# The first microseconds of a vision tower: the order of the first transfers and products, and two subtractions on another engine

## The diff under test

The transfers of block (0,0) are issued alone by SyncE, which waits for their landing before it issues the others; block (1,0) moves ahead of the late weights. ScalarE rounds block (0,0) before it issues the transfers of `wkv` and two small arrays. TensorE takes the products of block (0,0) in another order: high by high for both halves, then high by low, then low by high. VectorE makes `w_lo` ahead of the small remainder of the weights. GpSimd subtracts for blocks (0,2) and (1,0), and VectorE no longer does.

```diff
--- before.py
+++ after.py
@@ -367,11 +367,15 @@
             def row(n, done):
                 sp.dma_start(rows[n][:, :], a[n].rearrange("(o c) -> o c", o=1).broadcast_to([P, C])).then_inc(done, 16)
 
-            for j in range(NB):
-                load(0, j)
+            load(0, 0)
+
+            sp.wait_ge(raw_in[0], RAW)
+            load(0, 1)
+            load(0, 2)
             weight(gwkv, "ga_wkv", class_in)
             row("ga_ln_kv_g", class_in)
             weight(router, "w_router", class_in)
+            load(1, 0)
             weight(wq, "la_wq", late_in)
             weight(gwq, "ga_wq", late_in)
             for t, n in ((proj, "la_proj_w"), (mod_w, "mod_w"), (gproj, "ga_proj_w")):
@@ -381,9 +385,8 @@
 
             sp.dma_start(patch[:, 0:C], a["cls_tok"].rearrange("o t c -> (o t) c").broadcast_to([P, C]))\
                 .then_inc(tok_row_in, 16)
-            for g in (1, 2):
-                for j in range(NB):
-                    load(g, j)
+            for g, j in ((1, 1), (1, 2), (2, 0), (2, 1), (2, 2)):
+                load(g, j)
             sp.wait_ge(tok_row_made, 2)
             sp.dma_start(scratch_img[:, 0:TOK:TOK - 1, :], patch[:, :].unsqueeze(1).broadcast_to([P, 2, CW]))\
                 .then_inc(patch_out, 16)
@@ -454,11 +457,12 @@
             n += 2 + E
             assert n == MASKS
 
-            def split_lo(g, j):
+            def split_lo(g, j, begun=None):
 
                 c, n = BLKS[j]
 
-                begun = 2 * (NB * g + j - NB - 2)
+                if begun is None:
+                    begun = 2 * (NB * g + j - NB)
                 pool.wait_ge(lo_made, NB * g + j)
                 pool.wait_ge(hi_made, 2 * NB * g + 2 * j + 1)
                 pool.tensor_tensor(x_lo[:, 0:KFULL, c:c + n], x_raw[:, 0:KFULL, c:c + n],
@@ -472,7 +476,8 @@
                                   x_hi[END_LO:P, KFULL + 1, c:c + n].bitcast(F32), ALU.subtract).then_inc(lo_made, 1)
 
 
-            pool.wait_ge(lo_made, NB + 2)
+            split_lo(0, 2, begun=0)
+            split_lo(1, 0, begun=2)
             split_lo(1, 2)
 
 
@@ -647,12 +652,13 @@
                 if nxt:
                     front_keys(g + 1)
 
+            split_hi(0, 0)
             act.dma_start(col_vectors[:, :, :], a["cols"]).then_inc(fold_in, 16)
             act.dma_start(wkv[:, :, :], mpn(a["la_wkv"])).then_inc(fold_in, 16)
             act.dma_start(rows["la_ln_kv_g"][:, :],
                           a["la_ln_kv_g"].rearrange("(o c) -> o c", o=1).broadcast_to([P, C])).then_inc(fold_in, 16)
-            for j in range(NB):
-                split_hi(0, j)
+            split_hi(0, 1)
+            split_hi(0, 2)
             for n in range(4):
                 conv_move(0, 0, n)
             split_hi(1, 0)
@@ -1056,9 +1062,32 @@
                 return last
 
 
-            pe.wait_ge(w_split, W_SPLIT)
+            def conv_first():
+
+                c, w = BLKS[0]
+
+                def mm(m, wt, xt, k, start=False, stop=False):
+                    return pe.matmul(ps[:, m, 0:w], wt[:, k, P * m:P * m + P], xt[:, k, c:c + w], start=start, stop=stop)
+
+                pe.wait_ge(w_split, 1)
+                pe.wait_ge(hi_made, 1)
+                for m in range(2):
+                    for k in range(KFULL):
+                        mm(m, w_hi, x_hi, k, start=(k == 0))
+                pe.wait_ge(w_split, W_SPLIT - 2)
+                for m in range(2):
+                    for k in range(KFULL):
+                        mm(m, w_lo, x_hi, k)
+                pe.wait_ge(w_split, W_SPLIT)
+                pe.wait_ge(lo_made, 1)
+                for m in range(2):
+                    for k in range(KFULL):
+                        mm(m, w_hi, x_lo, k)
+                    mm(m, w_hi, x_hi, KFULL)
+                    mm(m, w_hi, x_hi, KFULL + 1, stop=True).then_inc(conv_done, 1)
+
+            conv_first()
             pe.wait_ge(masks_made, MASKS)
-            conv_part(0, 0, NPR)
             pe.wait_ge(fold_in, 48)
             turn_keys(0, wkv)
             value_bias(0, wkv, "la_ln_kv_b")
@@ -1066,7 +1095,7 @@
                 last = pe.matmul(ps[:, 5, 0:1], mean_ones[:, :], cols["class_emb"][:, m:m + 1],
                                  start=(m == 0), stop=(m == 1))
             last.then_inc(pre, 1)
-            conv_part(0, NPR, NPR)
+            conv_part(0, 2 * NPR, 6)
             pe.wait_ge(class_in, 48)
             turn_keys(1, gwkv)
             value_bias(1, gwkv, "ga_ln_kv_b")
@@ -1075,10 +1104,10 @@
             last.then_inc(pre, 1)
             pe.wait_ge(pre_v, WV_SCALED)
             value_means(0, wv_fold)
-            conv_part(0, 2 * NPR, 6)
+            conv_part(0, 2 * NPR + 6, 6)
             pe.wait_ge(pre_v, GWV_SCALED)
             value_means(1, gwv_fold)
-            conv_part(0, 2 * NPR + 6, 3 * NPR - 12)
+            conv_part(0, 2 * NPR + 12, 3 * NPR - 18)
             pe.wait_ge(pre_v, SQ_DONE)
             for m in range(2):
                 last = pe.matmul(ps[:, 7, 1:2], mean_ones[:, :], small[:, 4 + m:5 + m], start=(m == 0), stop=(m == 1))
@@ -1291,16 +1320,18 @@
             for k0, k1 in ((0, KFULL), (KFULL, KCH + 1)):
                 dve.tensor_copy(w_hi[:, k0:k1, :], w_conv[:, k0:k1, :]).then_inc(w_split, 1)
             dve.wait_ge(w_split, 2)
+            dve.tensor_tensor(w_lo[:, :, :], w_conv[:, 0:KFULL, :], w_hi[:, 0:KFULL, :].bitcast(F32), ALU.subtract)\
+                .then_inc(w_split, 1)
 
             dve.tensor_tensor(w_hi[:, KFULL + 1, :], w_conv[:, KFULL + 1, :], w_hi[:, KFULL + 1, :].bitcast(F32),
                               ALU.subtract).then_inc(w_split, 1)
-            dve.tensor_tensor(w_lo[:, :, :], w_conv[:, 0:KFULL, :], w_hi[:, 0:KFULL, :].bitcast(F32), ALU.subtract)\
-                .then_inc(w_split, 1)
-            dve.wait_ge(w_split, 3)
+            dve.wait_ge(w_split, 4)
             dve.tensor_tensor(w_hi[:, KFULL + 1, :], w_hi[:, KFULL + 1, :].bitcast(F32),
                               w_hi[:, KCH, :].bitcast(F32), ALU.add).then_inc(w_split, 1)
             def split_lo(g, j):
                 c, n = BLKS[j]
+                if g >= 1:
+                    dve.wait_ge(lo_made, NB * g + j)
                 dve.wait_ge(hi_made, 2 * NB * g + 2 * j + 1)
                 dve.tensor_tensor(x_lo[:, 0:KFULL, c:c + n], x_raw[:, 0:KFULL, c:c + n],
                                   x_hi[:, 0:KFULL, c:c + n].bitcast(F32), ALU.subtract)
@@ -1336,7 +1367,6 @@
             scale_values(wkv, wv_fold, "la_ln_kv_g")
             assert made == WV_SCALED
             split_lo(0, 1)
-            split_lo(0, 2)
             dve.wait_ge(class_in, 48)
             scale_values(gwkv, gwv_fold, "ga_ln_kv_g")
             assert made == GWV_SCALED
@@ -1635,7 +1665,6 @@
                     front(g + 1, beside_front)
 
             class_norm()
-            split_lo(1, 0)
             for i in range(4, 2 * NB):
                 window_sums(0, 0, i)
             front(0, lambda: split_lo(1, 1))
```

## What the kernel has to compute

```
pe = conv_general_dilated(pixel_values, conv_w, (14, 14), 'VALID')     # 128 x 256 x 12 x 12
red = grid.mean(axis=(3, 5))                                           # mean of each 3 x 3 window
q  = layernorm(red) @ la_wq;  k, v = layernorm(win) @ la_wkv
local_out = red + softmax(q k) v @ la_proj_w + la_proj_b
... global attention of one class query over local_out; patch_out = local_out @ mod_w + mod_b
h = concat(cls_tok, patch_out, cls_out)
h = h + attention(layernorm(h))
h = h + mixture_of_experts(layernorm(h))
```

## The kernel as it stood

| | before |
|---|---|
| measured time, median of 3 | 753.88 us |
| profiled execution, its span | 754.39 us, 752.9 us |
| TensorE busy | 673.3 us (89%) |
| VectorE, ScalarE, GpSimd busy | 499.9, 377.6, 282.1 us |
| TensorE busy in 0 to 85 us | 55.31 us |
| DMA share and rate, 5 to 10 us | 1.10, 277 GB/s |
| DMA share and rate, 35 to 40 us | 1.07, 246 GB/s |
| DMA share and rate, 45 to 55 us | 0.59, 157 GB/s |
| block (1,0): rounding by ScalarE starts | 40.99 us |

### Profiler output for the unedited kernel

One profiled execution on the slowest core, in us unless ns is written; L12 is line 12 of the kernel. 1 busy time (PEld: TensorE's weight loads), 2 busy tenths in 40 slices (PEclk: granted clock), 3 DMA queues, 4 the chain that ended last, 5 costly groups with the idle time before them and its releaser, 6 DMA issues.

```text
span 752.9 us, 15840 instructions
## 1 busy us (share of the span) xinstructions
PE 673.3 (89%) x5229; PEld 620.8 (82%) x5229; DVE 499.9 (66%) x1620; ACT 377.6 (50%) x785; POOL 282.1 (37%) x197
## 2 busy tenths in 40 slices
PE   0968999999999999999999999999996686179998
PEld 0967899999999999999999999999985554078877
DVE  3776676868677686866868676685784557861156
ACT  1343555555656555555555556555343433673343
POOL 2012544653556455365644536564001301340000
PEclk9999999999999999999999999999999779579999
DMA  9973072442616334271533517150040108300012
GB/s 246 239 176 114 1 201 75 127 127 69 188 26 176 83 112 133 62 192 36 162 99 96 138 57 195 52 145 9 1 118 13 32 0 240 96 1 1 0 44 84
DMA packets 56649, 74.67 MB, mean 99 GB/s; under 512 B 5203, under 2 KB 54055, under 8 KB 56615
## 3 DMA queue, kind: packets, MB, share of 16 engines
q1 hardware_dynamic: 55239, 72.80, 35.2%
q10 hardware_dynamic: 1376, 1.42, 0.7%
HBM read 69.34 MB, written 4.85 MB: 99 GB/s over the span
## 4 chain that ended last, share of the span: by engine, by line
PE 80%; DVE 7%; SPq 5%; ACT 3%; DMA 2%; issue 2%; POOL 0%; DVEq 0%
PE ps L792 29%; PE ps L949 9%; PE ps L979 9%; PE ps L941 5%; PE ps L1204 4%; SPq L338 3%; PE ps L831 3%; PE ps L855 2%; PE ps L1247 2%; PE ps L818 2%; PE ps L844 2%; PE ps L1216 2%; PE ps L1122 2%; PE ps L866 2%; PE ps L1132 2%
## 5 line engine op out<-in xcount | busy, mean ns | idle before, releaser
L464 POOL TENSOR_TENSOR x_lo<-x_raw,x_hi 128x1512 fp32r<-128x1512 f32 (+1 forms) x43 | 149.8, 3483 | 267.3 <-DVE patch L1465 107.3
L792 PE MATMUL ps<-x_hi,w_hi 128*128 128x378 f32 (+1 forms) x576 | 182.1, 360 | 22.5 <-DVE x_hi L1310 18.8
L792 PE MATMUL ps<-x_lo,w_hi 128*128 128x378 f32 (+1 forms) x384 | 132.8, 346 | 0.0
L792 PE MATMUL ps<-x_hi,w_lo 128*128 128x378 f32 (+1 forms) x384 | 132.3, 345 | 0.0
L792 PEld LDWEIGHTS ps<-x_hi,w_hi 128*128 128x128 f32 x576 | 106.9, 193 | 24.6 <-issue 20.1
L1561 DVE BATCH_NORM_STATS2 stats<-tok 126x6 f32<-126x256 f32 x160 | 63.1, 420 | 50.6 <-ACT tok L598 50.6
L949 PE MATMUL ps<-qk,pe_t 128*126 128x112 f32 x640 | 82.4, 271 | 0.0
L979 PE MATMUL ps<-spread,tok 126*128 126x112 f32 (+1 forms) x640 | 77.7, 276 | 2.4 <-DVE spread L1619 2.4
L979 PEld LDWEIGHTS ps<-spread,tok 126*128 126x128 f32 x640 | 73.8, 192 | 5.5 <-DVE spread L1619 5.4
L949 PEld LDWEIGHTS ps<-qk,pe_t 128*126 128x126 f32 x640 | 76.7, 190 | 0.0
L792 PEld LDWEIGHTS ps<-x_lo,w_hi 128*128 128x128 f32 x384 | 73.7, 192 | 0.5
(11 more groups left out here) (290 smaller groups left out, 1201.1 us busy)
## 6 DMA issues: line engine op xcount, KB each, us to landing
x_raw<-in_x SPq DMA_DIRECT2D x32, 756.0 KB
x_raw<-in_x SPq DMA_DIRECT2D x16, 792.0 KB
x_raw<-in_x SPq DMA_DIRECT2D x64, 94.5 KB
x_raw<-in_x SPq DMA_DIRECT2D x32, 112.2 KB
x_raw<-in_x SPq DMA_DIRECT2D x32, 99.0 KB
h_rows<-tower_rows SPq DMA_DIRECT2D x18, 127.0 KB
out_rows<-y_rows SPq DMA_DIRECT2D x18, 126.0 KB
tower_rows<-patch SPq DMA_DIRECT2D x16, 129.0 KB
```

The lines of the kernel that those rows point to most:

```text
L464: pool.tensor_tensor(x_lo[:, 0:KFULL, c:c + n], x_raw[:, 0:KFULL, c:c + n], x_hi[:, 0:KFULL, c:c + n].bitcast(F32), ALU.subtract).then_inc ...
L792: mm = pe.matmul(ps[:, m, 0:w], wt[:, k, P * m:P * m + P], xt[:, k, c:c + w], start=(i == 0), stop=(i == NPR - 1))
```

## Expected

The prediction took TensorE to bound the kernel from about 65 us, so only the prologue's hand-over counted. The last block's wait, 54.3 - 48 = 6.3 us, decided; the sum was 753.9 - 6.5 = 747.4 us, range 742.5 to 751.5.

## Timing with the edit

Slower: a run takes 1.1% more time than it did.

The changed kernel took 764.37 us (median of 4 runs, 759.14 to 768.43), the kernel before 755.0 us beside it (4 runs, 753.37 to 758.52). The ratio is 1.011, 95% interval 1.0066 to 1.0153: slower by about 1.1%, and clear of the noise. The forecast was 747.4 us.

What follows compares the result with a forecast made beforehand.

Steps and rivals of the forecast that it cites:

- The failed step: End of group 0 on TensorE: group 0 ends near 35 us, window sums come near 37 instead of 46.60.
- TensorE starves in the prologue, so feeding it earlier helps: Prologue, TensorE: first product waits until 18.75 us; the sixteen high-high products can run near 11 us, beside the subtractions.
- Block (0,0) and the weights, alone, land near 9 us instead of 12.5, and block (0,2) is rounded by 22: First transfers: about 2 MB alone at 277 GB/s takes about 9 us; block (0,2) rounded by about 22, before 25.64.
- GpSimd's subtraction costs its own 5.8 us a block, beside VectorE: Blocks given to GpSimd: three subtractions, 3.48 + 1.01 + 1.29 = 5.8 us a block, counted as an added cost.
- The loop keeps the 6.3 us: Group 1's last block: reaches GpSimd near 48 instead of 54.32 us; the TensorE-bound loop keeps the 6.3 us.
- The opposite outcome: Prologue: 2 us transfer gap and slower GpSimd splits delay blocks (1,1) and (1,2), about 756 us; slower by over 0.5%: 0.04.
- TensorE is busy in nine tenths or more of nearly every slice from about 65 us on: After the prologue: TensorE nearly always busy, so the time moves with the moment at which the prologue hands over.

Runs made afterwards that it cites:

- run 25: Not a label but a count: the kernel before the change, unedited, was run 25 times, with a median of 756.3 us.

## Looking back

### Why the prediction was wrong

(g,j) below is block j of image group g. The main cause of the loss: the early products of block (0,0) open a pause of 7.56 us on TensorE (to 29.64 us), in which the granted clock falls to 0.50, and with GpSimd subtracting it stays there until about 41 us and falls again behind the next wait. From the first product of block (0,1) to the last of group 0 the changed kernel took 18.7 us (29.64 to 48.38). With the pause filled by 38 products whose results are thrown away, and all else the same, it took 13.4 us (29.71 to 43.06) at a clock of 1.00, and the kernel 758.94 us instead of 764.37. That is 5.4 of the about 8 to 9 us lost; up to the last convolution product it is all of them but 0.1 (539.51 us, against 545.38 in the changed kernel and 539.43 in the kernel before). The Trainium skill, page "TensorE: Matmul & The Clock Gate", section "What's actually happening", says that "the default state is throttled, and activity releases the throttle"; the traces agree, as work of no use kept the clock up.

The failed step is the one that carried the early products over to the end of group 0 (near 35 us, with the window sums near 37): it moved TensorE's work forward in time at a constant rate. The work ended at 48.38 us and the window sums came at 53.99, for two reasons. The head start was worth nothing, since block (0,1) could not start earlier (29.64 us against 29.88 before). And the sum had no term for the clock, though the kernel before shows a granted clock of 0.66 in 45 to 50 us, right behind its own pause of 5.38 us. Even with the pause filled and VectorE subtracting, the last convolution product started only 0.5 us earlier than in the kernel before (538.97 against 539.43), where the forecast had a gain of 6.5.

The pause alone was not enough for the loss. The profiles of all kernels, by the mean granted clock of their first 65 us:

| kernel | granted clock, 0 to 65 us | last convolution product starts | median time |
|---|---|---|---|
| before | 0.97 | 539.43 us | 756.3 us (25 runs), 755.61 (13 runs) |
| changed | 0.82 | 545.38 us | 764.37 us |
| changed, transfers as before | 0.87 | 544.55 us | 763.01 us |
| changed, banks emptied earlier | 0.87 | 544.11 us | 763.1 us |
| changed, VectorE subtracting | 0.92 | 541.67 us | 760.62 us |
| order of the products alone | 0.95 | 539.74 us | 758.38 us |
| changed, pause filled | 0.95 | 539.51 us | 758.94 us |
| changed, pause filled, VectorE subtracting | 0.95 | 538.97 us | 756.88 us |

The order of the products alone has a pause of 5.21 us in which the clock falls, and yet it is only 0.3 us late at the last convolution product. The large loss needs the pause and GpSimd's subtractions together; taking away either gives back most of it (5.9 us for the pause, 3.7 for GpSimd).

Point by point:

- *TensorE starves in the prologue, so feeding it earlier helps.* Half right. The first product did come earlier, 13.10 against 18.75 us, though not at the 11 forecast, and block (0,0) was done near 20 instead of 27 us. But block (0,1) started at 29.64 us against 29.88 before. Its banks are emptied by ScalarE behind the rounding of block (0,2), and that waits for a transfer. In the kernel before, the second half of block (0,0) and the small products on `gwkv` and the router weights filled this very wait; now the former is done too early, and the latter, 2.5 us of work, stand behind the start of block (0,1). So even with the clock held up, group 0's last products began at 43.06 us, against 40.71 in the kernel before.
- *Block (0,0) and the weights, alone, land near 9 us instead of 12.5, and block (0,2) is rounded by 22.* Wrong. The estimate divided bytes by 277 GB/s, a rate of many transfers in flight. Alone, the DMA share fell to 0.28 and 0.06 in 8 to 12 us, and block (0,0) was rounded at 11.43 us instead of 12.56. Block (0,1) was then rounded at 21.14 us (before: 20.99), (0,2) at 26.93 (before: 25.64). With the transfers put back, the last convolution product started 0.8 us earlier than in the changed kernel (544.55 us), and the median was 1.4 lower (763.01), which is not clear of the noise.
- *GpSimd's subtraction costs its own 5.8 us a block, beside VectorE.* The durations were right (3.49, 1.01 and 1.30 us), but it is not beside: a VectorE operation of 0.16 us took 3.36 us and ended with GpSimd's, and two others beside the subtraction of block (0,2) together took 3.21 us instead of 0.62. The Trainium skill, page "SBUF — State Buffer", section "🔬 SBUF: two separate sides", has the port pair that the two share as "an exclusive lock, not a bandwidth split"; the trace agrees in the operation that took 3.36 us, which ended as GpSimd's did. Before the last window sums this drew out VectorE's chain of small operations, and TensorE waited 5.10 us there, against 3.52 with VectorE subtracting. Behind the longer wait the clock fell a second time (0.63 in 50 to 55 us), behind the shorter it did not (1.00); with the pause filled it fell behind a wait of 3.93 us too (0.61 in 45 to 50). With only the subtractions put back on VectorE the kernel took 760.62 us (3.8 less), and with the pause filled as well 756.88, about as before (ratio 1.0029, 0.9994 to 1.0063).
- *The loop keeps the 6.3 us by which block (1,2) reaches GpSimd earlier (48 instead of 54.32 us).* It reached GpSimd at 61.63 us, 7.3 later. The loop kept most of that and not all: at the end of the last convolution product the profiled executions were 6.0 us apart (546.0 against 540.0 us). A delay of 2.0 us at the window sums, with the pause filled (48.65 against 46.60), was gone by then. The forecast also put the 6.3 us in as 6.5, without a reason.
- *The opposite outcome was named* as late blocks (1,1) and (1,2), with the early products waiting in front of them, 756 us. The early products gained nothing, as named there, and the subtraction of both blocks was late, at 58.70 us instead of 51.32 and 61.63 instead of 54.32, but not by their transfers: ScalarE never waited for a transfer of group 1 after the change, and rounded (1,2) at 51.38 us, 0.7 earlier than before.
- *TensorE is busy in nine tenths or more of nearly every slice from about 65 us on, so only the hand-over of the prologue counts.* That overlooks the last quarter: in the ten slices from 565 us on seven are below nine tenths, and the kernels differ there too.

The parts, by the start of the last convolution product: the order of the products alone 0.3 us over the kernel before (539.74 against 539.43), GpSimd's subtractions with them 4.8 more (544.55), the gated transfers 0.8 more (545.38). The parts are not independent, as each meets the clock: GpSimd's 4.8 us are 0.5 where the pause is filled (539.51 against 538.97). The medians give 2.1, 4.6 and 1.4 us; the first is just clear of the noise (ratio 1.0044, 1.0008 to 1.0081), the other two are not.

Of the 9.9 us between the two profiled spans, 3.9 arose behind the convolution: 216.8 against 212.9 us from there to the end, with a granted clock of 0.63 against 0.80 in 605 to 645 us. The profiles of the six other kernels took 214.7 to 218.6 us there, in no order with what was done in the prologue: the longest is the one with the pause filled. The kernel before, run 25 times, had a median of 756.3 us, 1.9 over its profiled execution. So this part looks like the spread of runs; that none of it comes from the change is not shown. The profile of the products alone differs from the one before mostly here, by 3.6 us (216.5 against 212.9).

Open: why the half clock lasted to 41 us with GpSimd subtracting and to 34 us without, though TensorE had the same sequence of products from 30 us on. With the transfers as before it was 36 us with GpSimd and 32 without. That is one profile of each kernel, and chance is not ruled out.

### What to carry to other kernels

Work that TensorE does early is worth nothing until the next thing it waits for is early too: follow the start of the following block (which engine empties the bank, and what stands ahead of that in its order) before counting a gain. Where it is not earlier, the early work only gathers the waiting into one long pause, and the clock falls in it, at a price that depends on what follows (0.3 us here with VectorE subtracting and the transfers as before, 6.0 with the whole change); leave the products where they fill the gap. Two engines that run beside each other in the source may not do so on the chip, and a transfer that waits for another leaves the DMA engines idle while the last rows arrive. Before a difference of medians is put down to an edit, look at a fixed point in both profiles, here the last convolution product: a difference that is not there yet arises later.

### What was not expected of the hardware

- Shortening a pause was worth far less than filling it: with 3.23 and 1.67 us of waiting instead of 7.56 the clock still fell and the kernel took 763.1 us; with 0.36 us left, 758.94. The last convolution product started at 544.11 and 539.51 us, against 545.38 with the whole pause.
- After such a pause the clock did not come back with the first dense products. It returned about 4 us after them with VectorE subtracting (30.05 to 34.18 us), and 11 us after them with GpSimd subtracting (29.64 to about 41), with the same sequence of products on TensorE.
- A GpSimd subtraction of 3.6 us stretched a VectorE operation on 128x1 elements from 0.16 to 3.36 us.
- At the start, with only one block and the weights under way, the DMA share went 1.00, 0.28, 0.06 in three stretches of 2 us, and the last of some 2 MB took until 11.4 us.
